# Tall sums by 64-row matmuls, one step at a time, and both flat turnings at the end

## What was changed

- `picks` has one column of ones (31) instead of two half columns. The sum of a tall step is eight matmuls of 64x32 weights and 256 columns instead of four of 128x32. Those of the upper 64 rows write the first bank of `side`, those of the lower 64 rows the second. All 32 steps accumulate in these two banks.
- A tall step is summed by itself, four steps after it (six for a lent one), instead of in pairs five steps after the second.
- The first turning of flat sums and its copy, and the copy of the first 16 tall steps' sums, leave the loop. Behind the loop stand: the first turning, the tall sums that are left, the second turning, and layer 1 on the two flat chunks and then the two tall ones. The two tall chunks are copied one by ScalarE, one by VectorE. The rows of `w1` are reordered to fit.

```diff
-TURN = 2
-SUM_LAG = 5
+SUM_LAG, SUM_LAG_LENT = 4, 6
...
-        sum_ps = side[:, 1, 0:TB * P].rearrange("p (t n) -> p t n", n=P)
-        z_ps = x_ps[:, 0:TB, :]
+        sum_ps = side[:, :, 0:ROWS]
+        z_ps = [left[:, at, 0, 0:ROWS].rearrange("p (t n) -> p t n", n=P) for at in (H1_SLOT, slot(NSTEP - 2))]
...
-            nc.gpsimd.memset(picks[0:D, 30:31], 1.0)
-            nc.gpsimd.memset(picks[D:P, 31:32], 1.0).then_inc(picks_ready, 1)
+            nc.gpsimd.memset(picks[:, 31:32], 1.0).then_inc(picks_ready, 1)
...
@@ scalar, end
-                if k in Z_FLAT_AT: ...
-                if k in SUMS_AT: ...
+            for c in range(FLAT_CHUNKS):
+                if c:
+                    act.wait_ge(tall_summed, NTALL)
+                    nc.scalar.activation(zT[:, 0, :, :].rearrange("p t n -> p (t n)"), sum_ps[:, 0, :], ACT.Copy).then_inc(sums_by_act, 1)
+                act.wait_ge(z_in_psum, c + 1)
+                nc.scalar.activation(zT[:, TALL_CHUNKS + c, :, :], z_ps[c], ACT.Copy).then_inc(z_ready, 1)
...
@@ vector, end
+            dve.wait_ge(tall_summed, NTALL)
+            nc.vector.tensor_copy(zT[:, 1, :, :].rearrange("p t n -> p (t n)"), sum_ps[:, 1, :]).then_inc(sums_by_dve, 1)
...
@@ sum_tall(n)
-                for i in range(n, n + TURN):
-                    s = i % (NTALL // TALL_CHUNKS)
-                    for g in range(4):
-                        last = nc.tensor.matmul(sum_ps[32 * g:32 * (g + 1), :, :].rearrange("p t n -> p (t n)"),
-                                                picks[:, 30 - 2 * s:62 - 2 * s], tall[:, i % NTALLS, g * ROWS:(g + 1) * ROWS],
-                                                start=s == 0, stop=s == NTALL // TALL_CHUNKS - 1)
+                for g in range(4):
+                    for h in range(2):
+                        last = nc.tensor.matmul(sum_ps[32 * g:32 * (g + 1), h, :], picks[halves(h), 31 - n:63 - n],
+                                                tall[halves(h), n % NTALLS, g * ROWS:(g + 1) * ROWS],
+                                                start=n == 0, stop=n == NTALL - 1)
...
@@ tensor, loop and end
-                if k in Z_FLAT_AT:
-                    turn_z(Z_FLAT_AT[k])
-                if given + TURN <= NTALL and AT["tall", given + TURN - 1] <= k - SUM_LAG:
+                if given < NTALL and AT["tall", given] <= k - (SUM_LAG_LENT if AT["tall", given] in LENT else SUM_LAG):
                     sum_tall(given)
-                    given += TURN
+                    given += 1
             pe.wait_ge(prod_ready, dve_before(NSTEP - 3))
+            turn_z(0)
+            for n in range(given, NTALL):
+                sum_tall(n)
+            pe.wait_ge(prod_ready, dve_before(NSTEP - 1))
+            turn_z(1)
             pe.wait_ge(top_loaded, 16 * N_TOP)
-            for c in range(TALL_CHUNKS - 1):
-                pe.wait_ge(sums_ready, c + 1)
-                layer1(c, c == 0, False)
-            for c in range(FLAT_CHUNKS - 1):
+            for c in range(FLAT_CHUNKS):
                 pe.wait_ge(z_ready, c + 1)
-                layer1(TALL_CHUNKS + c, False, False)
-            turn_z(FLAT_CHUNKS - 1)
-            while given < NTALL: ...
-            pe.wait_ge(z_ready, FLAT_CHUNKS)
-            layer1(NCH - 1, False, False)
-            pe.wait_ge(sums_ready, TALL_CHUNKS)
-            layer1(TALL_CHUNKS - 1, False, True)
+                layer1(TALL_CHUNKS + c, c == 0, False)
+            pe.wait_ge(sums_by_act, 1)
+            layer1(0, False, False)
+            pe.wait_ge(sums_by_dve, 1)
+            layer1(1, False, True)
```

More of the change, by code:

```diff
@@ L72 @@
 TALL_CHUNKS = N_TALL // CHUNK_CELLS
+assert TALL_CHUNKS == 2
 FLAT_CHUNKS = NCH - TALL_CHUNKS
@@ L152, in w_piece @@
     return i // 2
-SUMS_AT = {AT["tall", NTALL // TALL_CHUNKS * (c + 1) - 1] + SUM_LAG: c for c in range(TALL_CHUNKS - 1)}
-Z_FLAT_AT = {AT["flat", CHUNK_CELLS * (c + 1) - 1, TB - 1] + END_LAG + NLEFT + 1: c for c in range(FLAT_CHUNKS - 1)}
 def build():
@@ L229, in build @@
         summed_by_dve = sem("summed_by_dve")
-        sums_ready = sem("sums_ready")
+        sums_by_act = sem("sums_by_act")
+        sums_by_dve = sem("sums_by_dve")
         z_in_psum = sem("z_in_psum")
@@ L314, in _ @@
                     if n >= NTALLS:
-                        pool.wait_ge(tall_summed, (n - NTALLS) // TURN + 1)
+                        pool.wait_ge(tall_summed, n - NTALLS + 1)
                     nc.gpsimd.tensor_tensor(tall_products(n), lent[:, lent_before(k) % NLENTS, :].rearrange("p (h c) -> p h c", h=2),
@@ L399, in multiply_tall @@
                 if n >= NTALLS:
-                    dve.wait_ge(tall_summed, (n - NTALLS) // TURN + 1)
+                    dve.wait_ge(tall_summed, n - NTALLS + 1)
                 nc.vector.tensor_tensor(tall_products(n), left_at(k), tall_right(n), ALU.mult).then_inc(prod_ready, 1)
@@ L479, in sum_tall @@
             def sum_tall(n):
[L481 to L485, removed]
-                for i in range(n, n + TURN):
-                    s = i % (NTALL // TALL_CHUNKS)
-                    for g in range(4):
-                        last = nc.tensor.matmul(sum_ps[32 * g:32 * (g + 1), :, :].rearrange("p t n -> p (t n)"),
-                                                picks[:, 30 - 2 * s:62 - 2 * s], tall[:, i % NTALLS, g * ROWS:(g + 1) * ROWS],
-                                                start=s == 0, stop=s == NTALL // TALL_CHUNKS - 1)
+                k = AT["tall", n]
+                if k in LENT:
+                    pe.wait_ge(lent_ready, lent_before(k) + 1)
+                else:
+                    pe.wait_ge(prod_ready, dve_before(k) + 1)
+                if n == 0:
+                    pe.wait_ge(prod_ready, dve_before(SPARE_STEP) + 1)
+                for g in range(4):
[3 more added lines that the diff above has]
+                                                start=n == 0, stop=n == NTALL - 1)
                 last.then_inc(tall_summed, 1)
@@ L499, in turn_z @@
                     pe.wait_ge(dense_loaded, 16)
-                if c:
-                    pe.wait_ge(z_ready, c)
                 for t in range(TB):
-                    last = nc.tensor.transpose(z_ps[:, t, :], z[:, t, c, :], ident[:, :])
+                    last = nc.tensor.transpose(z_ps[c][:, t, :], z[:, t, c, :], ident[:, :])
                 last.then_inc(z_in_psum, 1)
@@ L525, in _ @@
                     left_tall(k)
-                if k in Z_FLAT_AT:
-                    turn_z(Z_FLAT_AT[k])
-                if given + TURN <= NTALL and AT["tall", given + TURN - 1] <= k - SUM_LAG:
+                if given < NTALL and AT["tall", given] <= k - (SUM_LAG_LENT if AT["tall", given] in LENT else SUM_LAG):
                     sum_tall(given)
-                    given += TURN
+                    given += 1
             pe.wait_ge(prod_ready, dve_before(NSTEP - 3))
+            turn_z(0)
[3 more added lines that the diff above has]
+            turn_z(1)
             pe.wait_ge(top_loaded, 16 * N_TOP)
-            for c in range(TALL_CHUNKS - 1):
-                pe.wait_ge(sums_ready, c + 1)
-                layer1(c, c == 0, False)
-            for c in range(FLAT_CHUNKS - 1):
+            for c in range(FLAT_CHUNKS):
                 pe.wait_ge(z_ready, c + 1)
-                layer1(TALL_CHUNKS + c, False, False)
-            turn_z(FLAT_CHUNKS - 1)
-            while given < NTALL:
-                sum_tall(given)
-                given += TURN
-            pe.wait_ge(z_ready, FLAT_CHUNKS)
-            layer1(NCH - 1, False, False)
-            pe.wait_ge(sums_ready, TALL_CHUNKS)
-            layer1(TALL_CHUNKS - 1, False, True)
+                layer1(TALL_CHUNKS + c, c == 0, False)
[3 more added lines that the diff above has]
+            layer1(1, False, True)
             for c in range(K1):
@@ L566, in z_order @@
     out = []
-    for c in range(TALL_CHUNKS):
+    for i in range(2):
         for g in range(4):
-            for s in range(NTALL // TALL_CHUNKS):
-                m, a = tall_twins(c * NTALL // TALL_CHUNKS + s)
-                out += [(2 * m + g // 2, 2 * (a + g % 2) + i) for i in range(2)]
+            for n in range(NTALL):
+                m, a = tall_twins(n)
+                out.append((2 * m + g // 2, 2 * (a + g % 2) + i))
     for s in FLAT_CELLS:
```

## The computation

```python
e = stack([tbl_f[ids[:, f]] for f in range(32)], axis=1)      # batch x 32 fields x 64
idx_i, idx_j = triu_indices(32, k=1)                          # 496 pairs of fields
left = einsum('bpd,pde->bpe', e[:, idx_i], W)                 # a 64x64 matrix for each pair
z = sum(left * e[:, idx_j], axis=-1)                          # batch x 496
h = concatenate([z, dense_ctx], axis=1)                       # batch x 512
h = maximum(h @ W_top1 + b_top1, 0)                           # 512 -> 512
h = maximum(h @ W_top2 + b_top2, 0)                           # 512 -> 256
y = h @ W_top3                                                # 256 -> 1
```

## Baseline

| what | us |
|---|---|
| time, median of 3 runs (range) | 187.56 (187.27 to 187.84) |
| the profiled execution's own time | 187.15 |
| its span, slowest core (all cores 180.1 to 185.6) | 185.6 |
| TensorE busy, share of the span | 106.1 (57%) |
| GpSimd busy | 112.9 (61%) |
| ScalarE busy | 78.4 (42%) |
| VectorE busy | 70.9 (38%) |
| all 256 instructions of the tall sums (line 489), TensorE busy | 16.9 |
| start of the last multiplications of tall steps on VectorE (two, 2.57 us) | 168.10 |
| last reduction of a flat step on VectorE starts (two, 0.47 us) | 170.59 |

### Its profile

How to read it: one execution, slowest core, us unless ns; L and a number is a source line. 1 busy time by engine, 2 the same in 40 slices (tenths; PEclk the granted TensorE clock), 3 DMA queues, 4 the chain that set the end, 5 groups by cost and what they waited for, 6 DMA issues and landing times.

```text
span 185.6 us, 3051 instructions; the slowest of 8 cores (180.1 to 185.6 us)
## 1 busy us (share of the span) xinstructions
PE 106.1 (57%) x856; PEld 66.8 (36%) x856; DVE 70.9 (38%) x88; ACT 78.4 (42%) x528; POOL 112.9 (61%) x140
## 2 busy tenths in 40 slices
PE   0001111031111111114646999999999999999995
PEld 0000000010000000001524555555676778887682
DVE  0000000000000000000209898999999798978011
ACT  0022111021111111010009998989898989854111
POOL 4777777777877777840207695959595958622000
PEclk9999999999999999999999999999999999999999
DMA  4999999931111111110000000000000000000000
GB/s 35 265 303 319 332 317 312 321 113 28 28 28 26 23 28 30 28 21 0 0 0 4 0 2 5 0 0 2 4 0 4 2 7 0 5 0 0 4 0 0
DMA packets 5506, 12.04 MB, mean 65 GB/s; under 512 B 2161, under 2 KB 2162, under 8 KB 5362
## 3 DMA queue, kind: packets, MB, share of 16 engines
q1 hardware_dynamic: 3442, 9.76, 16.8%
q0 software_dynamic: 2048, 2.10, 5.8%
HBM read 11.85 MB, written 0.00 MB: 64 GB/s over the span
## 4 chain that ended last, share of the span: by engine, by line
another core or an unknown queue 51%; PE 44%; DVE 2%; issue 1%; ACT 0%; DVEq 0%; ACTq 0%
PE left L475 15%; PE left L462 12%; PE side L489 9%; PE left L508 4%; PE left L455 2%; PE left L553 2%; DVE flat L395 1%; DVE tall L401 1%; PE left L557 0%; PE side L503 0%; ACT h2T L363 0%; PE left L559 0%; ACT y_sb L365 0%; DVEq L411 0%
## 5 line engine op out<-in xcount | busy, mean ns | idle before, releaser
L395 DVE TENSOR_TENSOR flat<-left,rows 128x1024 f32<-128x1024 f32 x30 | 36.5, 1217 | 100.3 <-remote 95.9
L297 POOL DMA_INDIRECT rows<-tbl,ids_sb x64 | 60.6, 946 | 18.6 <-issue 17.0
L330 ACT ACTIVATE flat<-flat 128x64 f32<-128x64 f32 x240 | 57.5, 245 | 5.1 <-DVE flat L395 5.1
L437 PE MATMUL side<-ident,rows 128*128 128x128 f32 x32 | 14.3, 447 | 69.2 <-DMA rows<-tbl,ids_sb 48.5
L330 ACT ACTIVATION_READ_ACCUMULATOR flat<-flat 128x1 f32 x240 | 45.7, 191 | 0.0
L475 PE MATMUL left<-x,w 64*128 64x256 f32 x248 | 34.5, 399 | 7.1 <-DVE flat L395 4.0
L306 POOL TENSOR_TENSOR flat<-flat 128x256 f32<-128x256 f32 x30 | 21.9, 730 | 23.8 <-DVE flat L395 23.7
L323 ACT ACTIVATE x<-side 128x128 f32<-128x128 f32 x32 | 8.9, 277 | 60.8 <-PE side L437 39.5
L437 PEld LDWEIGHTS side<-ident,rows 128*128 128x128 f32 x32 | 5.8, 182 | 77.4 <-issue 77.4
L462 PE MATMUL left<-w,x 64*128 64x512 f32 (+2 forms) x192 | 31.4, 438 | 0.8 <-ACT x L323 0.7
L475 PEld LDWEIGHTS left<-x,w 64*128 64x128 f32 x248 | 23.2, 191 | 20.3 <-issue 18.7
(11 more groups left out here) (31 smaller groups left out, 26.2 us busy)
## 6 DMA issues: line engine op xcount, KB each, us to landing
w<-w_cross SPq DMA_DIRECT2D x15, 512.0 KB, 6.8
rows<-tbl,ids_sb POOLq DMA_INDIRECT x64
w_sb<-w SPq DMA_DIRECT2D x1, 1024.0 KB
w_sb<-w SPq DMA_DIRECT2D x1, 512.0 KB
w_own_sb<-w_own SPq DMA_DIRECT2D x1, 256.0 KB
ids_sb<-ids SPq DMA_DIRECT2D x1, 32.0 KB, 1.8
z<-dense SPq DMA_DIRECT2D x1, 16.0 KB
w_sb<-w SPq DMA_DIRECT2D x1, 1.0 KB
```

The source lines that it names most:

```text
L297: pool.indirect_dma_start(rows[:, t, f, :], None, tables[f], bass.IndirectOffsetOnAxis(ap=ids[:, t, f:f + 1], axis=0),).then_inc(rows_load ...
L330: last = nc.scalar.activation(pair, pair, ACT.Copy, accum_out=z[:, t, c, at + r:at + r + 1])
L395: nc.vector.tensor_tensor(out, factors, right, ALU.mult).then_inc(prod_ready, 1)
L437: nc.tensor.transpose(x_ps[:, i % K1, :], pair, ident[:, :]).then_inc(x_in_psum, 1)
```

## Timing with the edit

New time over old: 1.0304, so slower.

| what | us |
|---|---|
| changed kernel, median of 5 runs | 193.16 |
| before, median of the 5 runs beside it | 187.56 |
| ratio (95% interval) | 1.0304 (1.0281 to 1.0326): slower |
| changed kernel, execution shown below | 192.5, span 190.9 |

The profiled one of the five executions was disturbed (224.25 us, cores at a mean granted clock of 0.68 to 0.97) and does not enter the ratio, so the rows after are from a further execution, at a clock of 1.0 on all cores. Core 3 is shown throughout. It was the slowest core or within 0.7 us of it, except in the run with four steps at a time, where core 1 took 193.2 us and core 3 189.8.

A forecast was written before the change was run, and what follows sets the result against it. TensorE was taken to set the pace: 4.8 us from the sums plus 0.4 from the turning leaving the loop, limited by ScalarE to at most 3.8 and taken as 3.3, giving 184.2 us, range 182.4 to 188.4.

The forecast's parts named there:

- TensorE sets the pace: From about 103 us to the last step, TensorE is busy 10.00 of 10.00 us, VectorE 9.00, ScalarE 9.43.
- The sums now have the row layout of their neighbours, and the 0.2 us of changing over falls away: Tall sums on TensorE: 64 rows like the left steps, so the left step behind takes no 1.06 instead of 0.86 us.
- the 0.45 forecast: Cost in us of one step's tall sum after the change, against 0.6 before; 0.15 us gained on each of 32 steps.
- the whole 1.20 us: Cost of a pair of tall sums before: 1.00 us plus the slower left step behind it, taken as 0.6 a step.
- Twice the instructions at the same arithmetic: Tall sums: twice as many instructions of half the rows, arithmetic per step unchanged if both row halves run together.
- the way to a slower kernel that the prediction named: 16 instructions a step, about 0.054 us each, fed too slowly: a sum 0.86 us, about 195 us; slower had chance 0.15.
- VectorE and ScalarE cap the gain: ScalarE, busy 9.43 of 10 us, lets 67 us of steps shrink at most 3.8 us; VectorE nearly full after last lent step.
- the 184.2 forecast: Predicted kernel time in us, range 182.4 to 188.4; chance of faster by over 0.3% was 0.79.
- At the end nothing is gained or lost: After VectorE's last tall product, the remaining TensorE work again ends 8.0 to 8.2 us behind it.

## Review

### Why the kernel became slower, and where the prediction went wrong

**The main cause.** TensorE changes tile shape between the left steps (64 rows, 128 columns of weights) and the tall sums (32 columns of weights). Each visit to the sums costs about 0.36 us beyond its streaming: the sum takes 0.59 us where 0.43 would do, and the left step behind it 1.06 instead of 0.86. The change sums one step at a time, so there are 30 visits instead of 15 (the last three or four steps are summed in one). That is about 15 x 0.36 = 5.4 us on an engine that was already the one that set the pace; the measured loss is 193.16 - 187.56 = 5.6 us. With all of the change kept but the sums done in pairs again, the kernel took 187.38 us, the same as before. With the old 128-row sums and the old end, but one step at a time, it took 193.03; TensorE also waited 0.87 us once in it for ScalarE's copy of sums, which it does not in the changed kernel. With the changed kernel's visits, lag and buffers, but sums of 64x128 weights, the tile shape of the left steps, it took 184.7.

The Trainium skill, "TensorEngine Tiling (Array Packing)", section Key Properties, says that a change of tiling mode, as opposed to a change of tile within a mode, drains TensorE. With each rows-by-columns configuration taken as a mode, 64x32 tiles between 64x128 ones drain by that rule as 128x32 ones did, and the traces agree: the weight-load side stands idle 0.33 us ahead of each sum and 0.41 us behind it, and with 64x128 weights for the sums as well both gaps are gone.

**"TensorE sets the pace": right.** It is busy 10.00 of 10 us after the change, too, while VectorE and ScalarE fell from 8.98 and 9.26 to 8.61 and 8.75. Eight steps went from 9.51 to 10.24 us.

**"The sums now have the row layout of their neighbours, and the 0.2 us of changing over falls away": the step that failed.** It put the changeover down to 128 against 64 rows and overlooked 32 against 128 columns. Here both dimensions count. Sums of 64x32 weights, which differ from the left steps in columns alone, paid (193.16 us). Sums of 128x128 weights, which differ in rows alone, paid too (193.77 us, 1.06 us behind each sum). Sums of 64x128 weights, which differ in nothing, did not pay (184.7 us, 0.43 and 0.86 us). The last two runs left three quarters of the sums out and streamed the same 256 columns a step. With the changeover kept, a step's sum costs 0.59 + 0.20 = 0.79 us instead of the 0.45 forecast, against 0.60 in a pair before.

**How the old rows hid it.** A pair took 1.00 us for 2 x 0.43 = 0.86 us of streaming. The other 0.14 us was a part of the changeover, too, and a pair shared it; the prediction divided the whole 1.20 us by two, as if it grew with the steps, and so missed that halving the batch doubles a fixed cost. Its 0.45 us a step does not follow from its own terms either: 0.2 us a pair is 0.1 us a step, which leaves 0.50 of the 0.60 and 3.2 us of gain instead of 4.8. For a sum without any changeover 0.45 is about right, as the 0.43 above shows.

**"Twice the instructions at the same arithmetic": right.** Thirty-two 64-row instructions took 1.02 us, sixteen 128-row ones 1.00. That is 0.03 us an instruction, where the way to a slower kernel that the prediction named needed 0.054. So that way, instructions that cannot be fed fast enough, did not happen; the kernel became slower in another way. That it ended at 193 us, near the 195 of that rival, is coincidence.

**"VectorE and ScalarE cap the gain": supported, not shown.** With sums of 64x128 weights, so without changeovers, the kernel took 184.7 us, near the 184.2 forecast, although about 29 x 0.36 = 10.4 us had gone from TensorE against the changed kernel; only 193.16 - 184.7 = 8.5 came out. ScalarE was then busy 9.56 of 10 us in one window and VectorE 9.33 (the columns behind the length are TensorE, its weight loads, VectorE, ScalarE and GpSimd):

```profile
125.00:135.00 10.00, 9.91 (x82) 8.32 (x82) 9.33 (x13) 9.56 (x71) 7.70 (x11) 1.00 0.01 2
```

TensorE is at 9.91 there, so it is near its limit as well, and no run tells which of the three engines sets the floor. The forecast of the time needed a premise, no changeover, that the change does not fulfil.

**"At the end nothing is gained or lost": nearly right.** From the end of VectorE's last tall product to the end of layer 1 it was 8.0 us before (170.67 to 178.66) and 8.3 after (175.75 to 184.05), where 8.0 to 8.2 was forecast. To the end of TensorE's last matmul it was 12.9 and 13.2 us. The new order costs 0.3 us. The turning that left the loop pays for it: it had taken 0.37 us there, and the left step behind it 1.06 instead of 0.86. With the new end and the sums in pairs, the kernel took 187.38 us, as before.

### What to carry to other kernels

On TensorE, count the changes of tile shape between neighbouring groups of matmuls, not the instructions: both the height and the width of the weight tile count, and each visit has a fixed price that a batch shares. Before a batch is split, read that price from two places: the time of the visit over its streaming, and the extra on the first matmuls behind it. A batch can also be too long: where a neighbour engine lives on a few slots, a visit should not last longer than the work in them. With three slots and four steps' sums in one visit the kernel took 191.78 us, against 187.38 with two.

### What the runs showed of the hardware

- Eight tiles of 64x32 run together as well as four of 128x32: two steps' sums took 1.02 us with 32 instructions and 1.00 with 16. That is some 0.03 us for each of the 32 with its weight load.
- A change of either dimension of the tile costs nearly the same. The left step behind a sum took 1.06 instead of 0.86 us for sums of 128x32, 64x32 and 128x128 weights. The sum itself, done one step at a time, took 0.57, 0.59 and 0.63 us, against 0.43 with 64x128.
- The changeover shows on TensorE's load side, as idle time put down to "issue": 0.33 us before and 0.41 us after a sum of 64x32 or 128x32 weights. It does not show in TensorE's busy time, which stays at 10.00 of 10 us, as the matmuls of the two shapes still touch in the profile.
